# Cross-attention on one core: projections in beats 1 to 9, output projection in beats 10 to 15, and the maxima split by ScalarE and GpSimd in place of VectorE

### What is the reference?

```python
q = x @ Wq + bq; k = ctx @ Wk + bk; v = ctx @ Wv + bv      # (L,512), (S,128), (S,128)
scores = einsum('bkgld,bksd->bkgls', q, k) / sqrt(16) + mask
attn = softmax(scores, axis=-1)
out = einsum('bkgls,bksd->bkgld', attn, v).reshape(b, L, 512)
y = out @ Wo + bo + x
return (y - mean(y)) * rsqrt(var(y) + 1e-6) * gamma + beta
```

### What was edited?

The entries of the work lists are moved, `top_rows` on VectorE keeps only the reduction, and two new tasks, `mhigh` on ScalarE and `mlow` on GpSimd, make the two parts. The first preparations of a batch begin one step earlier, so the program gets one more step ahead (step -3), and the loop ends two steps earlier. On SyncE, step -3 is called ahead of step -2, and the steps behind the loop are those of `STEPS_AFTER`. The loads and roundings of the weights hang on the same tasks as before.

```diff
@@ -38,25 +38,27 @@
 ATTEND_AT = 8
 PV_AT = 10
 
-PE_WORK = [("mturn3", 16), ("y1.1", 33), ("y1.2", 33), ("y1.3", 34), ("k.0", -13), ("k.1", -13), ("mturn0", 4),
-           ("v.0", -11), ("v.1", -11), ("q0.0", -10), ("q0.1", -9), ("q1.0", -9), ("mturn1", 8), ("vturn", -7),
-           ("q1.1", -7), ("q2.0", -7), ("q2.1", -6), ("q3.0", -5), ("q3.1", -5), ("mturn2", 12), ("y0.0", 29),
-           ("y0.1", 29), ("y0.2", 30), ("y0.3", 31), ("y1.0", 31)]
-
-ACT_WORK = [("attn0", 16), ("c0", -16), ("c1", -15), ("x0", -14), ("x1", -13), ("attn1", 20), ("k", -10), ("v", -9),
-            ("attn2", 24), ("norm0", 41), ("vturn", -6), ("q0", -6), ("q1", -5), ("attn3", 28), ("q2", -4), ("q3", -3),
-            ("norm1", 46)]
-
-DVE_WORK = [("top3", 16), ("add0", 32), ("turn1", 17), ("scale1", 18), ("back1", 19), ("stats0", 35), ("top0", 4),
-            ("add1", 36), ("turn2", 21), ("scale2", 22), ("back2", 23), ("stats1", 39), ("top1", 8), ("turn3", 25),
-            ("scale3", 26), ("back3", 27), ("top2", 12), ("turn0", 13), ("scale0", 14), ("back0", 15)]
-
-POOL_WORK = [("attn0", 16), ("c0", -16), ("c1", -15), ("x0", -14), ("x1", -13), ("attn1", 20), ("k", -10),
-             ("attn2", 24), ("factors", 40), ("gamma0", 42), ("q0", -6), ("q1", -5), ("attn3", 28), ("q2", -4),
-             ("q3", -3), ("bias", 30), ("gamma1", 47)]
-
-SP_WORK = [("max3", 17), ("resid", 18), ("c", -29), ("x", -27), ("max0", 5), ("k_out", -8), ("mask", -7), ("max1", 9),
-           ("stack_k", -6), ("q_out0", -4), ("max2", 13), ("stack0", -3), ("q_out1", -2), ("out", 47), ("stack1", -1)]
+PE_WORK = [("mturn3", 16), ("k.0", -15), ("k.1", -15), ("v.0", -14), ("v.1", -13), ("q0.0", -13), ("mturn0", 4),
+           ("q0.1", -11), ("q1.0", -11), ("q1.1", -10), ("q2.0", -9), ("q2.1", -9), ("mturn1", 8), ("vturn", -7),
+           ("q3.0", -7), ("q3.1", -7), ("y0.0", 26), ("y0.1", 27), ("y0.2", 27), ("mturn2", 12), ("y0.3", 29), ("y1.0", 29),
+           ("y1.1", 30), ("y1.2", 31), ("y1.3", 31)]
+
+ACT_WORK = [("attn0", 16), ("mhigh3", 16), ("x0", -16), ("x1", -15), ("attn1", 20), ("mhigh0", 4), ("k", -12), ("v", -11), ("q0", -9), ("attn2", 24),
+            ("mhigh1", 8), ("q1", -8), ("norm0", 41), ("vturn", -6), ("q2", -6), ("q3", -5), ("attn3", 28), ("mhigh2", 12),
+            ("norm1", 45), ("c0", -18),
+            ("c1", -17)]
+
+DVE_WORK = [("top3", 16), ("turn1", 17), ("add1", 33), ("scale1", 18), ("back1", 19), ("stats0", 35), ("top0", 4),
+            ("turn2", 21), ("scale2", 22), ("back2", 23), ("stats1", 39), ("top1", 8), ("turn3", 25),
+            ("scale3", 26), ("back3", 27), ("top2", 12), ("turn0", 13), ("scale0", 14), ("back0", 15), ("add0", 31)]
+
+POOL_WORK = [("attn0", 16), ("mlow3", 16), ("c1", -16), ("x0", -15), ("x1", -14), ("attn1", 20), ("mlow0", 4), ("k", -12),
+             ("attn2", 24), ("mlow1", 8), ("q0", -8), ("factors", 40), ("q1", -7), ("gamma0", 42), ("q2", -5), ("bias", 27),
+             ("attn3", 28), ("mlow2", 12), ("q3", -4),
+             ("gamma1", 45), ("c0", -17)]
+
+SP_WORK = [("max3", 17), ("resid", 18), ("c", -30), ("x", -28), ("max0", 5), ("k_out", -10), ("mask", -7), ("max1", 9),
+           ("stack_k", -7), ("q_out0", -6), ("stack0", -5), ("max2", 13), ("q_out1", -3), ("stack1", -2), ("out", 47)]
 
 
 SCANS_AFTER = {"x": (4, 5), "k_out": (6, 7)}
...
@@ -78,9 +80,9 @@
     CH = H // P
     assert (LT, ST, CH, L, S) == (2, 2, 4, 256, 256) and NB % 2 == 0 and NB >= 6
 
-    STEPS_BEFORE = range(-2, 2)
-    LOOP_START, LOOP_END = 2, NB - 3
-    STEPS_AFTER = range(NB - 2, NB + 1)
+    STEPS_BEFORE = range(-3, 2)
+    LOOP_START, LOOP_END = 2, NB - 5
+    STEPS_AFTER = range(NB - 4, NB + 1)
 
     def exists(b):
         return not isinstance(b, int) or 0 <= b < NB
...
@@ -430,6 +433,11 @@
                                             ALU.subtract).then_inc(parts_done, 1)
                 if name.startswith("attn"):
                     split_attn(b, par, int(name[4]))
+                if name.startswith("mlow"):
+                    g = int(name[4])
+                    pool.wait_ge(top_high, GRPS * b + g + 1)
+                    nc.gpsimd.tensor_tensor(max_rows[:, g, 1, :], neg_max[:, g, :], max_rows[:, g, 0, :].bitcast(F32),
+                                            ALU.subtract).then_inc(max_rows_ready, 1)
                 if name == "bias":
                     pool.wait_ge(rows_in, 48)
                     pool.wait_ge(resid_loaded, 16 * (b + 1))
...
@@ -665,6 +673,12 @@
                     if grp == 0:
                         due(act, y_ready, LT * (b - 1))
                     nc.scalar.activation(attn_parts[par][0][:, grp, :], attn[grp % 2][:, :], ACT.Copy).then_inc(attn_high, 1)
+                if name.startswith("mhigh"):
+                    g = int(name[5])
+                    act.wait_ge(top_taken, GRPS * b + g + 1)
+
+                    due(act, max_in[g], 32 * b)
+                    nc.scalar.activation(max_rows[:, g, 0, :], neg_max[:, g, :], ACT.Copy).then_inc(top_high, 1)
                 if name in ("norm0", "norm1"):
                     lt = int(name[4])
                     act.wait_ge(norm_factors, 4 * (b + 1))
...
@@ -740,18 +755,11 @@
                                         ALU.add).then_inc(s2_masked, 1)
 
             def top_rows(b, g):
-                n = GRPS * b + g + 1
-                dve.wait_ge(mturn_pe, n)
+                dve.wait_ge(mturn_pe, GRPS * b + g + 1)
+
+                due(dve, max_rows_ready, GRPS * (b - 1) + g + 1)
                 nc.vector.tensor_reduce(neg_max[:, g, :], turn_bank[0:64, 0:2 * P].rearrange("c (t r) -> c r t", r=32),
                                         AX.X, ALU.max, negate=True).then_inc(top_taken, 1)
-                dve.wait_ge(top_taken, n)
-                dve.sem_inc(dve_passed)
-
-                due(dve, max_in[g], 32 * b)
-                nc.vector.tensor_copy(max_rows[:, g, 0, :], neg_max[:, g, :]).then_inc(top_high, 1)
-                dve.wait_ge(top_high, n)
-                nc.vector.tensor_tensor(max_rows[:, g, 1, :], neg_max[:, g, :], max_rows[:, g, 0, :].bitcast(F32),
-                                        ALU.subtract).then_inc(max_rows_ready, 1)
 
             def task(name, b, par):
                 if name.startswith("top"):
```

More of the change, by code:

```diff
@@ L351, in _ @@
                 scan_load(i)
+            step(-3, 1, None)
             step(-2, 0, None, scan_load)
@@ L363, in _ @@
                     sp.wait_ge(mask_loaded, 16 * (b + 1))
-            for t in STEPS_BEFORE[1:]:
+            for t in STEPS_BEFORE[2:]:
                 step(t, t % 2, general)
-            with sp.Fori(LOOP_START, LOOP_END - 2, 2) as t:
+            with sp.Fori(LOOP_START, LOOP_END, 2) as t:
                 step(t, 0, general)
                 step(t + 1, 1, general)
-            for t in range(NB - 4, NB + 1):
+            for t in STEPS_AFTER:
                 step(t, t % 2, general)
@@ L687, in step @@
                         task(name, b, b_par)
-                        if isinstance(t, int) and t == -2 and name == "c1":
+                        if isinstance(b, int) and b == 0 and name == "c1":
                             weight_high(0, stage_wk, wk)
@@ L693, in step @@
                             act.wait_ge(bias_scaled, 1)
-                        if isinstance(t, int) and t == -2 and name == "x1":
+                        if isinstance(b, int) and b == 0 and name == "x1":
                             for half in range(2):
                                 weight_high(2 + half, stage_wq, wq, SCALE, slice(half * H // 2, (half + 1) * H // 2))
-                        if isinstance(t, int) and t == -1 and name == "x1":
+                        if isinstance(b, int) and b == 1 and name == "x1":
                             act.wait_ge(w_in[4], 16)
@@ L708, in steps @@
                     step(t, t % 2, general)
+            step(-3, 1, False)
             step(-2, 0, False)
```

### What does the profiler show before the change?

The page is one execution under the profiler, slowest core; times in us unless marked ns, Lnnn a source line. Parts: engine busy times, 40 slices in busy tenths (PEclk is TensorE's granted clock), DMA queues, the critical chain, the costliest instruction groups (busy, mean ns, idle before and its releaser), DMA issues.

```text
span 749.9 us, 12220 instructions
## 1 busy us (share of the span) xinstructions
PE 633.3 (84%) x3746; PEld 338.4 (45%) x3746; DVE 569.6 (76%) x815; ACT 412.0 (55%) x615; POOL 338.4 (45%) x365
## 2 busy tenths in 40 slices
PE   3358698989989898988989898988989898987882
PEld 3336154544535354544545453544545453542331
DVE  3455687877878797878978797878878787977741
ACT  4313565565746566565747565565747565654551
POOL 5231223363554536363644545363635545350527
PEclk8657899998999999999999999999999999988877
DMA  8771625344272726354361727354362727062011
GB/s 307 225 219 37 171 95 133 109 139 140 76 188 66 201 82 163 112 148 128 93 196 65 198 65 174 95 162 128 101 175 74 187 65 198 31 164 42 4 56 57
DMA packets 58843, 94.97 MB, mean 127 GB/s; under 512 B 14400, under 2 KB 36928, under 8 KB 58816
## 3 DMA queue, kind: packets, MB, share of 16 engines
q1 hardware_dynamic: 58816, 94.66, 44.7%
HBM read 64.23 MB, written 29.36 MB: 125 GB/s over the span
## 4 chain that ended last, share of the span: by engine, by line
PE 48%; DVE 16%; DMA 15%; issue 11%; SPq 5%; POOL 2%; ACT 1%; DVEq 1%; POOLq 0%; ACTq 0%
PE s_pair L487 16%; PE work_bank L465 14%; DMA q_stack<-q_scratch 12%; PE sum_bank L520 11%; DVE tops L731 6%; PE work_bank L472 5%; DVE max_rows L751 2%; DVE max_rows L753 2%; SPq L300 2%; DVE neg_max L745 2%; SPq L262 2%; PE turn_bank L532 1%; DVE stats L791 1%; SPq L263 1%; DMA q_scratch<-q_parts 1%
## 5 line engine op out<-in xcount | busy, mean ns | idle before, releaser
L731 DVE TRANSPOSE_TENSOR_REDUCE tops<-s_pair 128x32 f32<-128x1024 f32 x256 | 318.9, 1246 | 117.9 <-PE s_pair L487 117.4
L637 ACT ACTIVATE probs<-s_pair 128x1024 f32<-128x1024 f32 x256 | 262.2, 1024 | 264.1 <-PE s_pair L487 263.8
L487 PE MATMUL s_pair<-q_stack,k_stack 50*128 50x512 f32 (+1 forms) x1024 | 203.4, 473 | 83.7 <-DMA q_stack<-q_scratch 49.0
L487 PEld LDWEIGHTS s_pair<-q_stack,k_stack 50*128 50x128 f32 (+1 forms) x1024 | 82.9, 196 | 204.3 <-DVE tops L731 100.6
L520 PE MATMUL sum_bank<-probs,v_ones 128*32 128x512 f32 x1024 | 149.3, 656 | 1.1 <-ACT probs L637 1.1
L398 POOL TENSOR_TENSOR attn_l<-attn,attn_h 128x256 fp32r<-128x256 f32 x64 | 47.2, 737 | 181.3 <-ACT attn_h L667 181.3
L465 PE MATMUL work_bank<-xT_h,wq_h 128*128 128x256 f32 x256 | 82.1, 321 | 3.9 <-DVE wq_l L809 3.9
L465 PE MATMUL work_bank<-xT_l,wq_h 128*128 128x256 f32 x256 | 73.9, 289 | 0.0
L465 PE MATMUL work_bank<-xT_h,wq_l 128*128 128x256 f32 x256 | 73.7, 288 | 0.0
L429 POOL TENSOR_TENSOR q_parts<-q_full,q_parts 128x256 fp32r<-128x256 f32 x64 | 46.9, 733 | 52.0 <-ACT q_full L655 52.0
L465 PEld LDWEIGHTS work_bank<-xT_h,wq_h 128*128 128x128 f32 x256 | 50.3, 196 | 39.7 <-issue 39.7
(11 more groups left out here) (72 smaller groups left out, 812.4 us busy)
## 6 DMA issues: line engine op xcount, KB each, us to landing
q_scratch<-q_parts SPq DMA_DIRECT2D x32, 512.0 KB, 4.8
q_stack<-q_scratch SPq DMA_DIRECT2D x64, 256.0 KB, 4.0
c_full<-in_ctx_cols SPq DMA_DIRECT2D x16, 512.0 KB, 3.8
x_full<-in_x_cols SPq DMA_DIRECT2D x16, 512.0 KB, 3.3
q_stack<-q_scratch SPq DMA_DIRECT2D x64, 128.0 KB, 4.9
resid<-in_x SPq DMA_DIRECT2D x16, 512.0 KB, 4.2
out_y<-normed SPq DMA_DIRECT2D x15, 512.0 KB, 2.8
k_scratch<-k_parts SPq DMA_DIRECT2D x16, 256.0 KB, 2.1
```

What stands on the lines that cost most here:

```text
L487: last = nc.tensor.matmul(dst[:, h, :], k_stack[par][r, grp, st * P:(st + 1) * P], q_stack[par][r, GROUPS * grp + 2 * pair:GROUPS * grp + ...
L637: nc.scalar.activation(probs[:, 2 * (i % 4):2 * (i % 4) + 2, :], s2_pair[:, :, :], ACT.Exp).then_inc(exp_done, 1)
L731: nc.vector.tensor_reduce(tops[:, grp, st, :].rearrange("p (k n) -> p k n", k=2)[:, :, 16 * pair:16 * (pair + 1)], s1_pair[:, :, :].rearra ...
```

### How fast was the old version?

| what | before |
|---|---|
| median of 3 runs | 751.18 us (750.93 to 755.37) |
| profiled execution, its own time | 751.69 us |
| its span | 749.9 us |
| TensorE (PE) busy | 633.3 us, 84% |
| VectorE (DVE) busy | 569.6 us, 76% |
| ScalarE (ACT) busy | 412.0 us, 55% |
| GpSimd (POOL) busy | 338.4 us, 45% |
| chain that ended last | PE 48%, DVE 16%, DMA 15%, issue 11%, SPq 5% |

### What was expected?

TensorE was taken as the bound wherever fed. A 41.7 us step less 2.49 and 1.7, plus 1.2, gives 38.7; 14 steps save 42 us, less some 3: 751 - 39 = 712 us, range 697 to 738.

### Faster or slower?

New time over old: 0.9688, so faster.

| | before | after |
|---|---|---|
| median | 753.09 us (4 runs) | 729.23 us (4 runs, 727.01 to 732.96) |
| ratio | | 0.9688, 95% interval 0.9632 to 0.9744 |
| span of the profiled execution | 749.9 us | 728.1 us (its own time 729.88 us) |

The change makes the kernel 3.1% faster.

A forecast was written before the change was run, and what follows sets the result against it.

The forecast's parts named there:

- the wait for the q load goes, with the slow clock behind it: End of each step: TensorE's 2.49 us wait for q_stack goes, and the low clock behind it, worth 1.7 us.
- some 5 us of room: The q_stack load moves two beats earlier, at about 2.6 us a beat: about 5 us free against the 2.49 us wait.
- this load was held up by the max rows ahead of it on SyncE: On SyncE, the q_stack load is issued only behind the third group's max rows (411.50 us), its four issues starting at 412.78.
- TensorE's own work would leave a step of about 37.5 us: Steady step: 41.7 - 2.49 - 1.7 = 37.5 us, nearly pure TensorE work; TensorE needs 36.93 us at full clock.
- 1.2 us a step should be given back for uneven beats and for the k projection behind GpSimd: Each step: 1.2 us lost to unbalanced beats and to beat 1's k projection behind GpSimd's context split and new task.
- the strongest way to the other side: Beat 1: k projection waits for GpSimd; 4 us TensorE idle every step with falling clock gives about 765 us.
- VectorE's relief counts for little, as TensorE takes over as the bound: Two small VectorE instructions leave each of four groups: 3.9 us a step at most, little of it counted.
- start and end stay as they were, or cost 3 us: Outside the 14 steps: some 3 us taken off the gain for an unchanged start and end.
- the 42 foretold for them: 14 steady steps: each 3.0 us shorter, at 38.7 us, together 42 us.

### Why the prediction held in direction and was too high in size

**The main cause of the outcome.** The change removes one wait of TensorE in each step and puts another in its place. Before, TensorE waited about 2.5 us for the load of the next batch's q (49.0 us in all); after, this wait is gone from all steps with attention, but the k projection, moved to beat 1, waits 1.8 us a step for the low part of the context (32.9 us in all, 8.1 of them once at the start), which GpSimd makes only behind two tasks that were not ready yet. In most steps both waits are followed by matmuls at the lower clock. With GpSimd's three tasks of beat 0 reordered and nothing else changed, the kernel took 688.09 us in place of 729.23, and a step 37.87 in place of 40.75 us. So the new wait took back about 40 us.

**That the wait for the q load goes, with the slow clock behind it: right.** The load is issued 10.4 us ahead of the next step's first transposes (8.0 before, 2.5 of them spent waiting), so some 5 us of room were gained, as foretold.

**That this load was held up by the max rows ahead of it on SyncE: true for a small part only.** The load reads back a DRAM write and starts 3.2 to 3.4 us behind that write's issue around the steps shown, with or without the max rows between. Before, the write had landed 2.8 us after its issue and the max rows added about 0.3 us, at most 0.9; after, the load starts 0.1 to 0.2 us behind the landing. What brought it forward by more than that is that the q projections that feed the write come earlier. The program has the load wait for the write's semaphore. That is what the Trainium skill asks for in DMA: Bandwidth & Descriptors, "Two DMAs through the same engine are not ordered": the engine that issues a dependent transfer should wait for the first one's semaphore.

**That TensorE's own work would leave a step of about 37.5 us: right, but not for this kernel.** It was reached, within 0.4 us, only once the new wait was taken away: 37.87 us, with TensorE busy 37.15 of 38 us.

**That 1.2 us a step should be given back for uneven beats and for the k projection behind GpSimd: the term that was mis-sized.** It measured about 3.3 us (40.75 less 37.5), of which 2.9 are the wait for the context's low part with its clock: 1.8 us idle, and 1.4 to 1.5 us in the steps in which the clock fell (41.2 against 39.7). The prediction named this wait as the strongest way to the other side and priced it at 4 us idle, but gave its likeliest case too little of it. (Its 765 us for that side is 38.7 + 4 = 42.7 us a step, 1.0 more than before, and so leaves out the slow clock that it names.) A better price was at hand in the trace before: GpSimd ended the attention split 3.0 us into a step (423.06 against 420.08 us) and a context split takes 1.27 us, which makes 4.3 us, while beat 1, at 2.6 us a beat and some 0.7 us of scores, asks for the result at about 3.3 us. That gives 1.0 us of idle in each step, still less than the 1.8 measured.

**That VectorE's relief counts for little, as TensorE takes over as the bound: wrong.** Put alone into the old work lists, the moved split gave 732.13 us, 2.7% less than before, with TensorE's matmuls waiting 0.3 us in ten steps for VectorE in place of 11.5, and its weight loads 25.9 in place of 51.4. The new lists alone, with the split still on VectorE, gave 729.14 us. Each gives as much as both together (729.23), and that made the relief look worthless. But with the context split early, it is worth about 19 us: 688.09 us with it, 707.24 without. In steps whose TensorE is busy 37 of 38 us, VectorE still stands in a handshake with it in every beat (scores, maximum, next scores), so the two small instructions (median 591 and 672 ns in the kernel of 707.24 us) delay the next scores in the beats that have them. With the context split late, the same move changed a step by only 0.15 us (40.90 against 40.75): the new wait, in beats 0 to 4, covered the largest part of it.

**That start and end stay as they were, or cost 3 us: wrong.** The first step with attention begins 8.5 us sooner. In the chain before, that start hung on the second batch's q load (issued from 78.27 us on, the one that counts 5.72 us on the way, first scores at 85.43); after, the load is no longer in the chain there. Both parts of the change move this start: it lies at 81.0 us with the split alone moved, at 72.8 with the new lists alone, at 78.1 with both (86.6 before). Why both together begin later than the new lists alone stays open. The end became 0.9 us longer. Of the 21.8 us that the spans differ, 14.2 come from the 14 steps, not the 42 foretold for them. So the range, 697 to 738 us around 712, held in part by luck: without the 8.5 us from the start, which nothing in the sum stood for, the time would have been about 738 us, at its upper end.

**What the slow clock is.** The granted clock is 0.50 over the 2.6 us behind the wait, and the matmuls of the k projection (128x256) follow each other every 0.21 us there, every 0.12 us in the kernel with the reordered tasks at 1.00. The Trainium skill, TensorE: Matmul & The Clock Gate, "Part 1: The HAM clock gate (the "warmup" mystery)", knows the same two levels, 1.2 and 2.4 GHz, set by how busy the engine has been; these runs agree.

### What carries over to other kernels?

An engine that works through its list in order makes a task as late as the latest task ahead of it: place the one whose input is ready first, and compare, for each task moved forward, the end of that list with the time its consumer reaches it. When two parts of a change each bring as much alone as both together, look for a wait that covers them; here, removing it showed another 5% and a worth of 19 us for the part that had looked useless. And price a pause of TensorE with the slow matmuls behind it: here 1.8 us of idle cost 3.3 us in each step in which the clock fell (41.16 against 37.83 us).

### What did the runs show of the hardware?

The clock did not fall behind every such wait. In the changed kernel TensorE was idle for 1.65 to 1.83 us at this place in each of the 14 steps; the clock fell to its lower level in 11 of them and stayed at 1.00 in three, after waits of the same length (1.65, 1.83 and 1.81 us). A step in which it fell was about 1.5 us longer. In the kernel without that wait, the granted clock was 1.00 from 80.5 to 613.0 us. That such falls make the executions of one kernel spread is not shown: the times of the changed kernel spread by 0.8% (727.01 to 732.96 us), those of the kernel without the wait by 1.0% (683.68 to 690.51). Within one trace the steady steps repeat far better: 13 of the 14 steps of that kernel took 37.81 to 37.83 us.
